# Rounding the quantisation steps of x one iteration later on VectorE

## The edit

The two rounding operations of x leave the end of VectorE's iteration, where they acted on `quant`, and act one iteration later on the same tile (then called `rescaled`), between the subtraction that makes `xT_lo` and the maximum of the next x. The scales of h and their reciprocal are left standing directly behind the maximum of h. GpSimd, ScalarE and TensorE keep their instructions and waits.

```diff
+                if rescaled.live:
+                    dve.wait_ge(x_mag_ready, rescaled.n + 1)
+                    round_up(dve, x_grid, x_mag, x_rounded)
+                    dve.wait_ge(x_rounded, rescaled.n + 1)
+                    dve.scalar_tensor_tensor(x_q[:, rescaled.parity, :], x_mag, STEP_MIN, x_grid, ALU.max,
+                                             ALU.subtract, reverse1=True).then_inc(x_grid_ready, 1)
                 if quant.live:
                     dve.tensor_reduce(x_amax, blocks16(row(quant)), AX_X, ALU.max, apply_absolute_value=True)\
                         .then_inc(x_amax_ready, 1)
...
-                if quant.live:
-                    dve.wait_ge(x_mag_ready, quant.n + 1)
-                    round_up(dve, x_grid, x_mag, x_rounded)
                 if mid.live:
                     dve.wait_ge(h_amax_ready, mid.n + 1)
                     unit(dve, h_unit[:, mid.parity, :], h_amax, h_scales)
-                if quant.live:
-                    dve.wait_ge(x_rounded, quant.n + 1)
-                    dve.scalar_tensor_tensor(x_q[:, quant.parity, :], x_mag, STEP_MIN, x_grid, ALU.max, ALU.subtract,
-                                             reverse1=True).then_inc(x_grid_ready, 1)
```

More of the change, by code:

```diff
@@ L1448, in iteration @@
             def iteration(m, at):
-                new, quant, nxt, mid, prev, late = (Tile(m, at, n) for n in (AHEAD, AHEAD - 1, 1, 0, -1, -JOIN))
+                new, quant, rescaled, nxt, mid, prev, late = (Tile(m, at, n) for n in (
+                    AHEAD, AHEAD - 1, AHEAD - 2, 1, 0, -1, -JOIN))
                 now = mid.parity
@@ L1462, in iteration @@
                                              ALU.mult, ALU.mult).then_inc(h_scaled, 1)
-                if quant.live:
-                    dve.wait_ge(x1_ready, quant.n + 1)
                 if nxt.live:
@@ L1468, in iteration @@
                                       xT_hi[:, nxt.parity].bitcast(F32), ALU.subtract).then_inc(xT_lo_ready, 1)
+                if quant.live:
+                    dve.wait_ge(x1_ready, quant.n + 1)
+                if rescaled.live:
[4 more added lines that the diff above has]
+                                             ALU.subtract, reverse1=True).then_inc(x_grid_ready, 1)
                 if quant.live:
```

## What the kernel has to compute

```python
def fp4_quant_dequant(x):
    xb = x.reshape(shape[:-1] + (shape[-1] // 16, 16))
    scale = jnp.maximum(jnp.max(jnp.abs(xb), axis=-1, keepdims=True) / 6.0, jnp.float32(1e-12))
    idx = jnp.searchsorted(_MID, jnp.abs(xb / scale))
    return (_GRID[idx] * jnp.sign(xb / scale) * scale).reshape(shape)
def fp4_linear(x, w):
    return jnp.einsum('bsk,nk->bsn', fp4_quant_dequant(x), fp4_quant_dequant(w))
def ffn(x, w_gate, w_up, w_down):                # 256 -> 704 -> 256
    h = jax.nn.silu(fp4_linear(x, w_gate)) * fp4_linear(x, w_up)
    return fp4_linear(h, w_down)
x = layernorm(x + attn(x, ...))                  # gated input, a scan over time, an output product
x = layernorm(x + ffn(x, w_gate, w_up, w_down))
```

## The kernel as it stood

| what | value |
|---|---|
| time, median of 3 runs | 1549.58 us (1548.13 to 1551.3) |
| profiled execution, its time / its span | 1550.26 / 1548.4 us |
| TensorE matmuls busy | 1501.2 us (97%) |
| VectorE busy | 1211.1 us (78%) |
| ScalarE busy | 924.6 us (60%) |
| GpSimd busy | 685.1 us (44%) |
| chain that ended last, by engine | DVE 28%, POOL 16%, issue 14%, ACT 7%, PE 4% |
| 700 to 1500 us: GpSimd L1201 waiting for VectorE L150 | 276.2 us in 97 waits |
| 700 to 1500 us: ScalarE L1375 waiting for GpSimd L1228 | 94.7 us in 97 waits |
| 700 to 1500 us: VectorE L135 on `x_grid` waiting for ScalarE L1433 | 36.0 us in 81 waits |

### Profiler output for the unedited kernel

How to read it: one execution, slowest core, us unless ns; L and a number is a source line. 1 busy time by engine, 2 the same in 40 slices (tenths; PEclk the granted TensorE clock), 3 DMA queues, 4 the chain that set the end, 5 groups by cost and what they waited for, 6 DMA issues and landing times.

```text
span 1548.4 us, 29450 instructions
## 1 busy us (share of the span) xinstructions
PE 1501.2 (97%) x8754; PEld 1317.9 (85%) x8754; DVE 1211.1 (78%) x2785; ACT 924.6 (60%) x2094; POOL 685.1 (44%) x1176
## 2 busy tenths in 40 slices
PE   6999999999978999999999999999999999999997
PEld 5788888888866988988989989989988988989886
DVE  3555666665436998999999999999999999999885
ACT  3333333343424776776776776676777777777765
POOL 1001010110005566566556556555665665665663
PEclk9999999999998999999999999999999999999999
DMA  4011111111000000000000000000000000000000
GB/s 148 28 41 41 41 41 41 43 38 55 14 24 1 21 22 28 26 22 27 24 24 24 24 24 24 24 27 21 24 27 20 24 27 22 22 27 24 25 25 25
DMA packets 48928, 46.69 MB, mean 30 GB/s; under 512 B 4336, under 2 KB 48624, under 8 KB 48880
## 3 DMA queue, kind: packets, MB, share of 16 engines
q1 hardware_dynamic: 48192, 45.96, 9.6%
q10 hardware_dynamic: 688, 0.13, 0.1%
HBM read 29.30 MB, written 16.78 MB: 30 GB/s over the span
## 4 chain that ended last, share of the span: by engine, by line
DVE 28%; POOL 16%; issue 14%; ACT 7%; PE 4%; POOLq 0%; DVEq 0%; ACTq 0%; DMA 0%
DVE h_q L150 6%; POOL h_q L1205 5%; POOL x_grid L1211 4%; DVE xT_lo L1467 3%; DVE x_tok L1470 2%; POOL h_q L1201 2%; POOL x_tok L1226 2%; DVE x_grid L135 2%; DVE x_tok L135 2%; ACT bank L1433 2%; DVE x_first L1461 2%; DVE x_tok L1522 2%; DVE x_tok L1474 2%; PE bank L1248 2%; ACT r_even L1383 2%
## 5 line engine op out<-in xcount | busy, mean ns | idle before, releaser
L1248 PE MATMUL bank<-guT_hi,xT_hi 128*128 128x512 f32 (+1 forms) x768 | 299.5, 390 | 0.0
L1248 PE MATMUL bank<-guT_hi,xT_lo 128*128 128x512 f32 (+1 forms) x768 | 287.8, 375 | 0.0
L1248 PE MATMUL bank<-guT_lo,xT_hi 128*128 128x512 f32 (+1 forms) x768 | 286.6, 373 | 0.0
L1201 POOL TENSOR_TENSOR h_q<-h_q,x_tok 128x64 f32<-128x64 f32 x128 | 37.6, 294 | 368.1 <-DVE h_q L150 368.1
L1344 PE MATMUL bank<-wdT_hi,hT_hi 128*128 128x256 f32 x640 | 180.9, 283 | 2.1 <-ACT hT_lo L1408 2.0
L1205 POOL TENSOR_TENSOR h_q<-h_q,x_tok 128x704 f32<-128x704 f32 x128 | 178.4, 1393 | 10.0
L1344 PE MATMUL bank<-wdT_hi,hT_lo 128*128 128x256 f32 x640 | 181.1, 283 | 0.0
L1344 PE MATMUL bank<-wdT_lo,hT_hi 128*128 128x256 f32 x640 | 180.9, 283 | 0.0
L305 POOL TENSOR_TENSOR r_even<-x_tok,Dbc 128x1024 f32 x14 | 33.8, 2413 | 324.5 <-PE bank L340 324.5
L1248 PEld LDWEIGHTS bank<-guT_lo,xT_hi 128*128 128x128 f32 x768 | 145.4, 189 | 21.7
L1248 PEld LDWEIGHTS bank<-guT_hi,xT_lo 128*128 128x128 f32 x768 | 144.5, 188 | 22.1
(11 more groups left out here) (207 smaller groups left out, 4410.4 us busy)
## 6 DMA issues: line engine op xcount, KB each, us to landing
out_dram<-r_even SPq DMA_DIRECT2D x124, 128.0 KB, 1.7
x_tok<-in_L_attn_x_dram SPq DMA_DIRECT2D x30, 512.0 KB, 3.6
r_even<-in_L_attn_x_dram SPq DMA_DIRECT2D x60, 128.0 KB, 2.1
r_even<-in_L_attn_x_dram SPq DMA_DIRECT2D x2, 512.0 KB, 5.6
w_all<-in_L_ffn_w_down_dram SPq DMA_DIRECT2D x1, 704.0 KB, 7.7
w_all<-in_L_ffn_w_gate_dram SPq DMA_DIRECT2D x1, 640.0 KB, 5.5
w_all<-in_L_ffn_w_up_dram SPq DMA_DIRECT2D x1, 640.0 KB, 6.6
x_first<-in_L_attn_x_dram SPq DMA_DIRECT2D x4, 128.0 KB, 2.1
```

Of the source, the lines that this page charges most:

```text
L1201: pool.tensor_tensor(blocks16(h_q[:, INNER:KCH * P]), blocks16(h_mag[:, INNER - KLAST:INNER]), spread(h_unit[:, prev.parity, (INNER - KLAS ...
L1248: mm = pe.matmul(flat[:, a:b], x[:, kh, :], w[:, kh, a:b], start=i == 0, stop=i == len(todo) - 1)
```

## Timing with the edit

The edit cost 8.1% of the run time.

The changed kernel takes 1674.39 us (median of 5 runs, 1674.12 to 1677.08) against 1549.58 us; the ratio is 1.0811 with a 95% interval of 1.0797 to 1.0826. It is 125 us slower.

A forecast was written before the change was run, and what follows sets the result against it. A circle through three engines bounds the last block, TensorE close behind; about 0.85 - 0.15 = 0.7 us a tile over 128 tiles is 90 us, taken as 78 us after absorption, giving 1628 us, range 1585 to 1650 us.

The forecast's parts named there:

- a slack that did not show: Over 128 tiles: TensorE, the pipeline's ends and a little slack absorb some of 90 us, leaving 78 us.
- The circle: Last block: a circle through three engines bounds it, 7.99 us between GpSimd's starts on h, with TensorE close behind, 97% busy.
- a second way: Through GpSimd's norm factors and ScalarE: L1375 released at 1212.63, xT_hi ended at 1213.77, just before xT_lo began at 1213.95.
- the recorded one: Way in the chain of waits: GpSimd's product over x, ScalarE's magnitudes, the rounding of x, then VectorE's order.
- The roundings on both ways: Two roundings, 0.42 us each, behind xT_lo and ahead of h's rounding: an ordinary tile gets about 0.7 us longer.
- xT_lo 0.1 to 0.2 us earlier: Ahead of xT_lo: the cut wait and rounding gain only 0.1 to 0.2 us, as xT_lo must still follow xT_hi.
- the new overlap of the engines was only allowed to give back: Tile closing a state group: it pays about 0.85 us, less what a changed overlap gives back.

## Afterwards

### Why the prediction was wrong

The forecast was 1628 us, in a range of 1585 to 1650 us; 1674.39 us were measured. The direction and the main mechanism were right. One term was missing, and 12 us were taken off for a slack that did not show.

**The circle, right.** The forecast said that the last block is bound by a circle, a chain of work through three engines that leads from one start of GpSimd's product over h to the next and so sets the time of a tile, and that a second way through it, GpSimd's norm factors and ScalarE's xT_hi, is nearly as long as the recorded one. After the change xT_lo waits for xT_hi in all 81 tiles between 850 and 1600 us, 108.7 us in total; the wait for the magnitudes of x, which the change cut, gave no more than a shorter way from ScalarE's start to xT_lo, by 0.16 us on average.

**The roundings on both ways, right; this is the main cause of the outcome.** The two roundings were put behind xT_lo and ahead of the rounding of h, and in an ordinary tile the stretch from xT_lo to the maximum of x went from 0.33 to 1.13 us, 0.80 us more. The forecast had 0.85 us. Less the small gain ahead of xT_lo, this is about 85 of the 125 us: so much stays when the second cost, below, is taken out. With both roundings moved ahead of h's scaling (and the wait for the normalised x back ahead of xT_lo), the kernel took 1549.25 us, 1.0004 of the time before (0.9992 to 1.0016). That removes the second cost below as well. With the roundings moved only directly ahead of xT_lo, which leaves h's scaling early, it took 1597.57 us: 77 us less than the changed kernel.

**xT_lo 0.1 to 0.2 us earlier: gained, then lost.** The forecast took xT_hi to keep its place in the circle, so that xT_lo would start a little sooner. From ScalarE's start to xT_lo the tile did become 0.14 us shorter, but ScalarE itself started later, and xT_lo came 5.21 us after GpSimd's start instead of 5.07.

**The step that failed: the second way was taken at its old length, and the new overlap of the engines was only allowed to give back.** The forecast's sum, 0.85 less 0.15, so 0.7 us a tile or 90 us, has no term for a longer way through GpSimd's norm factors, and lets TensorE, the pipeline's ends and slack absorb 12 us of it. The second way became 0.32 us a tile longer, and nothing was absorbed: 0.97 us a tile, times 128, is 124 of the 125 us measured.

The change brings h's scaling forward by over 1 us, onto GpSimd's last small product of the norm factors. That product went from a median of 203 to 500 ns, and ScalarE, which it releases, began 0.53 us after its start instead of 0.24. Averaged over all tiles between 800 and 1500 us the product went from 0.20 to 0.52 us; times 128 that is 41 us. The run that made h's scaling wait for that product took it back to 204 ns and the kernel to 1633.2 us, a gain of 41 us by the ratios. This kernel, with the collision taken out, lies 5 us from the forecast; its mean tile is 0.70 us over that of the kernel before, as the sum had it, and the closeness of the total owes something to luck, as the 12 us taken off had no measured source. A second, smaller collision adds to it: the scale of x on VectorE (16 elements a partition) went from 0.17 to 0.37 us behind GpSimd's product over x, which costs 0.10 us of the ordinary tile, but 0.02 us on average, because some tiles had it before the change.

The Trainium skill, "SBUF — State Buffer", section "SBUF: two separate sides", states that a VectorE operation with two SBUF inputs and a GpSimd operation that reads SBUF take one pair of ports under an exclusive lock: the one that starts first keeps it for the whole instruction, the other stands still. The trace agrees for the small product: the scaling of h reads two tensors in SBUF, and the product that began under it ended 0.06 us after it; in the 10 of 76 tiles in which the product began first, it took 0.20 us. It does not agree for the GpSimd operation just before (the power, 128x2 elements, 0.70 us): in the other 66 tiles the scaling began 0.20 to 0.38 us before the power had ended and still took 0.89 us. That a lock lengthens the product, rather than some other conflict of the two, no run here shows by itself; that the early scaling does, the run with the added wait shows.

**TensorE's new wait, a rival that falls.** The changed kernel holds TensorE's state step until x is rounded, with 141 us of idle time ahead of it. With the roundings directly ahead of xT_lo, holding that step until the scales of x were written put 80 us of idle time there and left the time at 1597.56 against 1597.57 us. A stall of 141 us was not tested by itself.

### What to carry to other kernels

Where two ways of nearly equal length lead to the same point, cutting the recorded one gains only their difference, and work that is moved behind their meeting point is paid in full. Before an instruction is brought forward, look in the timeline at what the engine beside it does at the new time: an operation of 0.9 us can land on one of 0.2 us that others wait for. Ask, too, where the idle time will be after the change; work that waits for nothing belongs ahead of that wait, as the variant with the roundings ahead of h's scaling shows.

### What the runs showed of the hardware

A collision between VectorE and GpSimd shows in neither engine's idle time. The record of the one held up just gets longer. A short one ends with the other's: 0.50 instead of 0.20 us on GpSimd under h's scaling, 0.84 us where it began 0.10 us after the scaling. A long one runs on behind it: h's scaling on VectorE took 1.19 instead of 0.91 us where it began 0.18 us after GpSimd's product over x, and ended 0.75 us after it. Both directions occur, and in these pairs the one that began earlier was not lengthened. Not every overlap is a collision: under the end of GpSimd's power operation the scaling kept its 0.89 us.

In these runs a collision cost time only where something on the circle waits for the operation held up. With the roundings ahead of h's scaling, GpSimd's product over x had a median of 1.20 instead of 0.62 us, and the kernel took 1549.25 us, as before the change.

So one wait more made the changed kernel faster: h's scaling, held until the norm factors were done, took 41 us off 1674 us.
